# Last two slots of a fused attention and fp4 FFN layer: the second rows' third norm as two VectorE steps, gate_up issued before down, down cut into two runs, the last unscale on VectorE

### What does this kernel compute?

```python
x = x + xattn(layernorm(x), ctx)      # self-attention, cross-attention, relu FFN 256-1024-256,
                                      # each added to its input and followed by a norm (g1..g3)
x = x + fp4_ffn(layernorm(x))

def fp4_quant_dequant(x):             # blocks of 16 along the last dim
    scale = max(max(abs(block)) / 6, 1e-12)
    idx = searchsorted(MID, abs(x / scale))       # MID: 7 midpoints of the 8-value grid
    return GRID[idx] * sign(x) * scale

def fp4_ffn(x):                       # every operand of a product is quantized first
    h = silu(fp4_linear(x, w_gate)) * fp4_linear(x, w_up)     # 256 -> 704
    return fp4_linear(h, w_down)                              # 704 -> 256

# third norm, in xattn:  y = (z3 - mean) * rstd * g3 + beta3,  z3 = y2 + ff
# residual:              x1 = x + y
# last norm:             xn = (x1 - mean) * rstd
```

### What does the change do?

All of it lies in the `tail` functions.

- VectorE: `centred` and `scaled_sum` take the row tile t, and do the second rows too: (z3 - mean) * g3, then times rstd plus the residual. They replace a shift on VectorE, a normalisation on ScalarE and a product and a sum on GpSimd. `ff_sum` of the second rows stands before `x_max` of the first; `hT_lower`, `rows_lift`, `rows_drop`, `split_lower` and `down_add` stand at other places.
- GpSimd: waits for the two shifts of the last norm before its next scaling; `unscale_x` of the second rows ahead of `unscale_h`; the unscale of the last part is now done on VectorE (`last_unscale`).
- ScalarE: `abs_rows` ahead of `abs_x`; `split_upper` two steps later.
- TensorE: gate_up of the first rows ahead of down; each down of group g in a run of 4 and a run of 2 of the 6 column chunks (FIRST_RUN = 4), a transpose between them; `split_turn` after the first gate_up of the second rows; both blocks of 6 keep_busy matmuls are left out, the block of 17 stays.

```diff
@@ -253,6 +253,7 @@
         FF2_TURN = FC // 4
         FIRST = 3
         HEAD = 3
+        FIRST_RUN = IC // 2 + 1
         DIAG, FULL = 2, 3
         TURNED = 2 * 512
 
@@ -591,35 +592,33 @@
                 pool.tensor_tensor(blocks(hs[:, 1, PARTS[s]]), blocks(hh[:, 1, PARTS[s]]),
                                    per_block(h_rec[:, 1, PART_BLOCKS[s]], n), ALU.mult).then_inc(part_scaled, 1)
 
-            def part_unscale(s):
-                pool.wait_ge(part_grid, s + 1)
-                n = part_width(s) // BLK
-                pool.tensor_tensor(blocks(hq[:, 1, PARTS[s]]), blocks(ha[:, 1, PARTS[s]]),
-                                   per_block(h_div[:, 1, PART_BLOCKS[s]], n), ALU.mult).then_inc(part_set, 1)
+            def part_unscale():
+                pool.wait_ge(part_grid, 1)
+                n = part_width(0) // BLK
+                pool.tensor_tensor(blocks(hq[:, 1, PARTS[0]]), blocks(ha[:, 1, PARTS[0]]),
+                                   per_block(h_div[:, 1, PART_BLOCKS[0]], n), ALU.mult).then_inc(part_set, 1)
 
             def tail(b, h):
                 g = h - 1
                 power(3, b, g, F, (0,))
                 power(4, b, g, F, (0,))
+                pool.wait_ge(ln_shift[4], 1)
                 scale_h(b, g, 1)
                 scale_x(b, g, 0)
                 power(3, b, g, F, (1,))
                 unscale_x(b, g, 0)
-                pool.wait_ge(ln_out[3], T * PAIRS - 1)
-                pool.tensor_tensor(z3[:, 1, :], z3[:, 1, :], g3_row[:], ALU.mult).then_inc(y3_set, 1)
-                x1_sum(b, g, 1)
                 power(4, b, g, F, (1,))
+                pool.wait_ge(ln_shift[4], 2)
                 scale_x(b, g, 1)
+                unscale_x(b, g, 1)
                 unscale_h(b, g, 1)
-                unscale_x(b, g, 1)
                 scale_h(b, h, 0)
                 wait(pool, hq_grid, b, g, Q, T, T)
                 wait(pool, hq_turned, b, g, Q, T, T)
                 part_scale(0)
                 unscale_h(b, h, 0)
                 part_scale(1)
-                part_unscale(0)
-                part_unscale(1)
+                part_unscale()
 
             def head():
                 power(0, 0, 0, 0, (0, 1))
@@ -939,21 +938,17 @@
                 g = h - 1
                 hT_upper(b, g, 0)
                 last_norm(b, g, 0)
+                abs_rows(b, g, 1)
                 abs_x(b, g, 0)
-                abs_rows(b, g, 1)
-                wait(act, ln_rstd[3], b, g, F, T, T)
-                act.wait_ge(ln_shift[3], T * PAIRS - 1)
-                act.activation(z3[:, 1, :], z3[:, 1, :], ACT.Identity, bias=nm[3][:, 1:2],
-                               scale=rs[3][:, 1:2]).then_inc(ln_out[3], 1)
                 xT_upper(b, h, 0)
                 last_norm(b, g, 1)
                 last_silu(b, h, 0, 0)
                 abs_x(b, g, 1)
                 last_silu(b, h, 0, 1)
                 xT_upper(b, h, 1)
-                split_upper(b, g)
                 last_silu(b, h, 1, 0)
                 abs_rows(b, h, 0)
+                split_upper(b, g)
                 last_silu(b, h, 1, 1)
                 part_lifted_abs(b, h, 0)
                 part_lifted_abs(b, h, 1)
@@ -1208,17 +1203,22 @@
                 last.then_inc(hq_turned, 1)
 
             def down(b, h, t):
-                wait(pe, hqT_hi_set, b, h, Q, T, t + 1)
-                wait(pe, hqT_lo_set, b, h, Q, T, t + 1)
-
-                wait(pe, z1_set, b, h, A - 1, T, t + 1)
+                down_run(b, h, t, 0, IC)
+
+            def down_run(b, h, t, i0, i1):
+                if i0 == 0:
+                    wait(pe, hqT_hi_set, b, h, Q, T, t + 1)
+                    wait(pe, hqT_lo_set, b, h, Q, T, t + 1)
+
+                    wait(pe, z1_set, b, h, A - 1, T, t + 1)
                 o = O[t][:, 0:D]
-                for i in range(IC):
+                for i in range(i0, i1):
                     hi, lo = hqT_hi[:, t, P * i:P * (i + 1)], hqT_lo[:, t, P * i:P * (i + 1)]
                     mm(o, hi, wd_hi[:, i, :], start=(i == 0), stop=False)
                     mm(o, hi, wd_lo[:, i, :], start=False, stop=False)
                     last = mm(o, lo, wd_hi[:, i, :], start=False, stop=(i == IC - 1))
-                last.then_inc(down_done, 1)
+                if i1 == IC:
+                    last.then_inc(down_done, 1)
 
             def ff2(b, h, t, fs):
                 if t == 0:
@@ -1420,21 +1420,20 @@
                 g = h - 1
                 keep_busy(TR[1][:], 17)
                 turn_xq(b, h, 0)
-                down(b, g, 0)
                 last_gate_up(b, h, 0, 0)
+                wait(pe, hqT_lo_set, b, g, Q, T, 1)
                 last_gate_up(b, h, 0, 1)
-                wait(pe, h_set, b, h, Q, 2 * T, 1)
-                keep_busy(bank(0), 6)
+                down_run(b, g, 0, 0, FIRST_RUN)
                 turn_xq(b, h, 1)
+                down_run(b, g, 0, FIRST_RUN, IC)
+                last_gate_up(b, h, 1, 0)
                 split_turn(b, g)
-                last_gate_up(b, h, 1, 0)
                 last_gate_up(b, h, 1, 1)
                 pe.wait_ge(first_hi, 1)
                 pe.wait_ge(first_lo, 1)
-                down(b, g, 1)
+                down_run(b, g, 1, 0, FIRST_RUN)
                 last_turn(b, h)
-                wait(pe, h_set, b, h, Q, 2 * T, 2 * T)
-                keep_busy(bank(2), 6)
+                down_run(b, g, 1, FIRST_RUN, IC)
                 part_turn(b, h, 0)
                 wait(pe, x2_set, b, h, Q + 1, T, 1)
                 down(b, h, 0)
@@ -1879,19 +1878,19 @@
                 if front:
                     shift(0, b, h + 1, 0, (0, 1))
 
-            def centred(b, h):
-
-                wait(dve, ln_aggr[3], b, h, F, T, 1)
+            def centred(b, h, t):
+
+                wait(dve, ln_aggr[3], b, h, F, T, t + 1)
                 dve.wait_ge(rows3_in, 16 * 2)
-                v.scalar_tensor_tensor(z3[:, 0, :], z3[:, 0, :], mv[3][:, 0, 0:1], g3_row[:],
+                v.scalar_tensor_tensor(z3[:, t, :], z3[:, t, :], mv[3][:, t, 0:1], g3_row[:],
                                        ALU.subtract, ALU.mult).then_inc(y3_set, 1)
 
-            def scaled_sum(b, h):
-
-                wait(dve, y3_set, b, h, F, T, 1)
-                wait(dve, ln_rstd[3], b, h, F, T, 1)
-                wait(dve, xb_set, b, h, F, T, 1)
-                v.scalar_tensor_tensor(x1[(h - F) % 2][:, 0, :], z3[:, 0, :], rs[3][:, 0:1], xb[:, 0, :],
+            def scaled_sum(b, h, t):
+
+                wait(dve, y3_set, b, h, F, T, t + 1)
+                wait(dve, ln_rstd[3], b, h, F, T, t + 1)
+                wait(dve, xb_set, b, h, F, T, t + 1)
+                v.scalar_tensor_tensor(x1[(h - F) % 2][:, t, :], z3[:, t, :], rs[3][:, t:t + 1], xb[:, t, :],
                                        ALU.mult, ALU.add).then_inc(x1_set, 1)
 
             def rows_lift(b, h, t):
@@ -1957,6 +1956,13 @@
                 v.tensor_tensor(hqT_lo[:, 0, :], R[:, 0:IW], f32(hqT_hi[:, 0, :]),
                                 ALU.subtract).then_inc(hqT_lo_set, 1)
 
+            def last_unscale():
+                dve.wait_ge(part_grid, 2)
+                dve.wait_ge(part_set, 1)
+                n = part_width(1) // BLK
+                v.tensor_tensor(blocks(hq[:, 1, PARTS[1]]), blocks(ha[:, 1, PARTS[1]]),
+                                per_block(h_div[:, 1, PART_BLOCKS[1]], n), ALU.mult).then_inc(part_set, 1)
+
             def part_lower(s):
                 dve.wait_ge(part_hi, s + 1)
                 v.tensor_tensor(hqT_lo[:, 1, TURNED_PARTS[s]], part_turned_bank(s),
@@ -1967,31 +1973,29 @@
                 ff_sum(b, g, 0)
                 z3_stats(b, g, 0)
                 aggregate(3, b, g, F, 0)
-                centred(b, g)
-                scaled_sum(b, g)
+                centred(b, g, 0)
+                scaled_sum(b, g, 0)
                 x1_stats(b, g, 0)
                 aggregate(4, b, g, F, 0)
                 h_scale(b, g, 1)
                 h_reciprocal(b, g, 1)
                 last_shift(b, g, 0)
+                ff_sum(b, g, 1)
                 x_max(b, g, 0)
                 x_scale(b, g, 0)
                 x_reciprocal(b, g, 0)
-                ff_sum(b, g, 1)
                 z3_stats(b, g, 1)
                 aggregate(3, b, g, F, 1)
+                centred(b, g, 1)
                 x_lift(b, g, 0)
                 x_drop(b, g, 0)
-                wait(dve, ln_rstd[3], b, g, F, T, T)
-                v.scalar_tensor_tensor(nm[3][:, 1:2], mv[3][:, 1:2, 0], -1.0, rs[3][:, 1:2],
-                                       ALU.mult, ALU.mult).then_inc(ln_shift[3], 1)
-                hT_lower(b, g, 0)
-                rows_lift(b, g, 1)
-                xT_lower(b, h, 0)
+                scaled_sum(b, g, 1)
                 x1_stats(b, g, 1)
                 aggregate(4, b, g, F, 1)
+                xT_lower(b, h, 0)
+                hT_lower(b, g, 0)
                 last_shift(b, g, 1)
-                rows_drop(b, g, 1)
```

(7 more changed lines are left out.)

### Where does the old version spend its time?

How to read it: one execution, slowest core, us unless ns; L and a number is a source line. 1 busy time by engine, 2 the same in 40 slices (tenths; PEclk the granted TensorE clock), 3 DMA queues, 4 the chain that set the end, 5 groups by cost and what they waited for, 6 DMA issues and landing times.

```text
span 598.5 us, 12474 instructions
## 1 busy us (share of the span) xinstructions
PE 563.8 (94%) x4054; PEld 535.5 (89%) x4054; DVE 495.5 (83%) x1220; ACT 374.6 (63%) x779; POOL 385.8 (64%) x466
## 2 busy tenths in 40 slices
PE   4798879999999999999999999999999999999886
PEld 2677779999999999999999999999999999999785
DVE  4889898887988888887988888887988878877775
ACT  3666575766667575766667674866667674757231
POOL 3657667676767667675767666666767666675543
PEclk9797999999999999999999999999999999999999
DMA  7701010010201010010101010010201010000000
GB/s 228 241 2 37 0 28 19 1 55 1 62 1 55 2 34 30 0 53 0 61 0 53 0 42 19 0 53 0 61 2 35 3 36 1 19 2 19 0 10 27
DMA packets 18743, 19.31 MB, mean 32 GB/s; under 512 B 1536, under 2 KB 18192, under 8 KB 18704
## 3 DMA queue, kind: packets, MB, share of 16 engines
q1 hardware_dynamic: 18704, 18.82, 10.4%
HBM read 14.62 MB, written 4.19 MB: 31 GB/s over the span
## 4 chain that ended last, share of the span: by engine, by line
PE 73%; DVE 6%; POOL 5%; issue 5%; ACT 2%; POOLq 0%; DVEq 0%; ACTq 0%
PE R L1124 6%; PE R L1126 6%; PE R L1125 6%; PE O L1176 5%; PE TR L1029 5%; PE O L1239 4%; PE R L1194 4%; PE R L1196 4%; PE R L1195 4%; PE O L1241 4%; PE O L1240 4%; PE O L1218 3%; PE O L1220 3%; PE O L1219 3%; PE R L1029 3%
## 5 line engine op out<-in xcount | busy, mean ns | idle before, releaser
L461 POOL TENSOR_TENSOR rs<-mv,neg_half 128x1 f32<-128x1 f32 (+1 forms) x112 | 68.2, 619 | 32.1 <-DVE mv L1589 30.9
L1124 PE MATMUL R<-gu_hi,xqT_hi 128*128 128x352 f32 x240 | 80.2, 334 | 2.9 <-ACT hT L743 2.0
L1194 PE MATMUL R<-y2T_hi,w_hi 128*128 128x256 f32 x256 | 77.5, 303 | 4.6 <-ACT e_diag L777 1.7
L754 ACT ACTIVATE hqT_hi<-R 128x768 fp32r<-128x768 f32 x29 | 23.6, 812 | 86.8 <-PE R L1029 86.8
L1126 PE MATMUL R<-gu_hi,xqT_lo 128*128 128x352 f32 x240 | 77.3, 322 | 0.0
L1125 PE MATMUL R<-gu_lo,xqT_hi 128*128 128x352 f32 x240 | 77.2, 322 | 0.0
L1239 PE MATMUL O<-w_hi,hT_hi 128*128 128x256 f32 x256 | 74.5, 291 | 0.9 <-POOL hT_lo L496 0.9
L1196 PE MATMUL R<-y2T_hi,w_lo 128*128 128x256 f32 x256 | 73.2, 286 | 0.0
L1195 PE MATMUL R<-y2T_lo,w_hi 128*128 128x256 f32 x256 | 73.1, 285 | 0.0
L1241 PE MATMUL O<-w_hi,hT_lo 128*128 128x256 f32 x256 | 71.9, 281 | 0.0
L1240 PE MATMUL O<-w_lo,hT_hi 128*128 128x256 f32 x256 | 71.7, 280 | 0.0
(11 more groups left out here) (197 smaller groups left out, 1830.7 us busy)
## 6 DMA issues: line engine op xcount, KB each, us to landing
x_in<-in_x SPq DMA_DIRECT2D x16, 256.0 KB, 2.9
x_res<-in_x SPq DMA_DIRECT2D x16, 256.0 KB, 2.8
out<-x SPq DMA_DIRECT2D x32, 128.0 KB, 1.9
ctx_rows<-in_ctx SPq DMA_DIRECT2D x16, 64.0 KB, 2.5
hT<-in_L_xattn_w SPq DMA_DIRECT2D x1, 1024.0 KB, 7.3
hh<-in_L_xattn_w SPq DMA_DIRECT2D x1, 768.0 KB, 8.7
wd_raw<-in_L_ffn_w_down SPq DMA_DIRECT2D x1, 704.0 KB, 9.4
w_raw<-in_L_ffn_w_gate SPq DMA_DIRECT2D x1, 640.0 KB, 4.4
```

What stands on the lines that cost most here:

```text
L1124: mm(o, xh, gu_hi[:, c, m, cols], start=(c == 0), stop=False)
L1194: mm(o, w1_hi[:, c, cols], y2T_hi[:, c, :], start=(c == 0), stop=False)
```

### How long did it take before?

| what | value |
|---|---|
| time, median of 3 runs (lowest to highest) | 600.66 us (599.99 to 603.07) |
| profiled execution, its own time | 600.61 us |
| its span | 598.5 us |
| PE, busy | 563.8 us (94%) |
| DVE (VectorE), busy | 495.5 us (83%) |
| POOL (GpSimd), busy | 385.8 us (64%) |
| ACT (ScalarE), busy | 374.6 us (63%) |
| granted TensorE clock, mean over the span | 0.989 |

### What happened to the run time?

The edit hardly moved the run time (-0.48%).

| | time, median us | lowest to highest | executions |
|---|---|---|---|
| before | 601.91 | 599.99 to 604.98 | 17 |
| after | 599.12 | 597.20 to 602.34 | 17 |

The ratio is 0.9952, 95% interval 0.9934 to 0.997: a gain of 2.9 us, between 1.8 and 4.0. The profiled execution took 599.96, its span is 597.4 with a mean granted clock of 0.994.

What follows compares the result with a forecast made beforehand. The tail was taken as bound by a chain of short steps across VectorE, GpSimd, ScalarE and TensorE. About 3.4 us earlier at the second rows' unscale, less 0.4, gave a gain of 3.0 to 3.3: 597.5 us, range 596.0 to 599.6.

Steps and rivals of the forecast that it cites:

- the path: In the tail: second rows' third norm in two VectorE steps of about 0.5 us, then their transpose, through to the last sum.
- Faster by over 0.5%: Whole kernel: chance 0.54, against 0.40 for within 0.5% and 0.06 for slower by over 0.5%.
- The shift: 128x1 step on VectorE, 1.38 us before: GpSimd would no longer start a scaling beside it.
- The first transpose: First rows' transpose in the tail: put at 567.3 us instead of 568.57, with gate_up straight behind its split.
- The second transpose: Second rows' transpose in the tail: near 574.4 us instead of 577.86, their unscale coming about 3.4 earlier.
- The give-back: After the second transpose: about 0.4 us lost, as two split_lower steps now stand inside the last rows' VectorE chain.
- The last 6.4 us: From last_lower to the last sum: TensorE runs almost without a gap and the stretch keeps its length.
- The clock: Way to a slower kernel: TensorE waits longer, granted clock falls in the last 20 us, about 603.5 us; slower's chance 0.06.

### Why the prediction came out as it did

The measured outcome is 0.9952 of the time before (0.9934 to 0.997), 599.12 us against 601.91. The forecast was 597.5 from 600.66, a gain of 3.2, with a range of 596.0 to 599.6. The size of the gain was met, and so was the path: the second rows' norm, their transpose, the last sum. Some terms were not. "Faster by over 0.5%" had been given the larger chance, 0.54; the gain is 0.48%, and its interval reaches to both sides of 0.5%. That the timed 2.9 lies so near to 3.2 is in part luck, for the trace of one execution shows 1.48, and 2.30 at a full clock.

**Main cause: the second rows' chain of norms, shortened in two places, each of which carries about half.** Measured from the last ff2 to the last sum at a full clock, the tail took 36.70 us before and 34.40 after (with four filler matmuls that kept TensorE busy), 2.30 less.
- With the third norm of the second rows put back on ScalarE and GpSimd the tail took 35.61, so the two VectorE steps are worth 1.21 (that kernel had no fillers, but its trace shows a full clock as well).
- With GpSimd's wait for the first rows' shift taken out of the kernel with fillers, the 128x1 shift took 1.38 beside a 1.39 GpSimd scaling instead of 0.16, and the tail took 35.53. So the wait is worth 1.13.
- If the two add up, they make 2.34 of the 2.30. Each was taken out of the new kernel alone, never both at once. What else was moved (gate_up ahead of down, down in two runs, the fillers left out, the last unscale on VectorE) then adds up to about nothing at a full clock, but its parts were not taken out one by one, and the norm may need them: put alone on the kernel before, it left the tail at 36.91 with the clock at 0.50 for a while, and the time at 0.9973 of before (0.9944 to 1.0002).

The timed executions bear out the wait: without it the median was 599.53 instead of 598.25. For the norm they say less. With the old norm back, five of ten executions, at a mean clock of 0.991 or more, took 598.40 to 599.74 with a median of 598.79, against 598.22 for the nine with the new norm and fillers at such a clock. The other five, at lower clocks, took 602.39 to 605.43, and most of the difference of the medians comes from them.

**The shift.** The prediction had the shift no longer stretched beside GpSimd, and that held: 0.16. The page "SBUF — State Buffer" of the Trainium skill, section "SBUF: two separate sides", says that VectorE and GpSimd share a pair of ports as an exclusive lock held for a whole instruction, which a VectorE step with two SBUF inputs takes against a GpSimd one that reads SBUF. The trace agrees: the 128x1 step, which reads two tiles of SBUF, lasted as long as the GpSimd scaling beside it, 1.38 and 1.39, while the maximum over 128x256, with one input, took 0.42 beside that scaling and 0.42 without it.

**The first transpose, forecast 1.3 earlier,** came 1.00 earlier (8.40 us into the tail instead of 9.40). The GpSimd unscale ahead of it took 0.80 instead of 0.62, for one of the new VectorE steps of the norm now runs beside it.

**The second transpose, forecast 3.4 earlier: the step that was mis-sized.** It came 2.85 earlier at a full clock (15.84 us into the tail instead of 18.69) and 1.92 in the traced execution of after. The unscale ahead of it did begin as forecast, 3.42 earlier (14.59 instead of 18.01), and the lift, out of GpSimd's way, took 0.43 instead of 1.15. But the forecast did not see that the change puts the drop of the other rows beside the very unscale that the transpose waits for: it took 1.20 instead of 0.62. With that drop one place later the transpose came 0.58 sooner and the tail took 33.80 instead of 34.40. With this term the transpose would have been put 2.8 earlier, and the gain at 2.4 to 2.7.

**The give-back, forecast 0.4 for two VectorE steps that split off the low parts.** From 2.85 at the transpose 2.33 were left when the low part of the last group's first rows began and 2.30 at the last sum: 0.5 given back. It went where it was forecast: the first product behind the transpose came 2.83 earlier, the next 2.34. The two steps took 0.87 of that chain, and a drop between the two products took 0.89 instead of 1.41. The last 6.4 us stayed as forecast (6.43 after, 6.44 before).

**The clock.** The prediction named a fall of the granted clock as the way to a slower kernel, and gave it to the last 20 us. In after's traced execution it fell to 0.50 for about 3 us, earlier, in the first rows' gate_up, which took 5.5 instead of 3.9; at the end that cost 0.82. It did not turn the sign. The kernel before with TensorE's new order alone took 606.37 us: its tail was 6.45 longer, 3.90 of that from waits of the queues on one another, and TensorE, idle for 3.37, then ran at half clock for some 10 us.

**Why the median gained more than the trace.** The traced tail is 1.48 shorter, at full clock 2.30, and the interval of the timed gain is 1.8 to 4.0. Of the executions with a mean granted clock of 0.997 or more, six of before have a median of 600.17 and four of after with fillers, timed beside them, one of 597.86, which is 2.31 less. The two such executions of after itself took 597.20 and 597.67, and in a later batch five of before have a median of 600.73, so timed gains up to 3.3 stand on record at such a clock. How often the clock falls in the tail of either kernel is not known, since the timed executions left no windows; that part stays open.

### What carries over to other kernels?

Where two engines slow each other, look for a small step on the chain that stands beside a long one: a wait of 0.3 us on the engine with slack (GpSimd) saved 1.13 here. When a step is moved away from such a neighbour, list what comes to stand in its old place, for the same loss can come back: here the lift became 0.72 shorter and the unscale 0.58 longer. And an order is a property of all queues together: TensorE's new list, with the other engines' old lists, made the kernel 0.6% slower.

### What did the runs show of the hardware that was not expected?

- A gap alone does not tell whether the granted clock falls. After idled 0.61 and 1.02 us about its first transpose and the clock fell to 0.50; with the old norm put back it idled 0.48 and 2.42 at the same place and the trace shows 1.00. The ten executions of that last kernel split into 598.40 to 599.74 and 602.39 to 605.43, with mean clocks of 0.991 and more and 0.986 and less. The page "TensorE: Matmul & The Clock Gate" of the Trainium skill, Part 1, says that the point at which the clock changes differs between runs of one kernel; these two groups would fit that, but no run here shows where the clock of the slower one fell.
- In the kernel with TensorE's order alone TensorE idled for 3.37 us at a granted clock of 1.00, and the clock fell only at about 591, when it was at work again. It then stayed at 0.50 through 594 to 596, where TensorE was idle, and through the busy windows to 601.6. VectorE idled 2.76 for the down of the last first rows, against 1.26 before.
